# Token quarters on 32 partitions, full-width weight products and a moved gelu part in the expert stage of a decoder layer

## The diff under test

The tokens stay on the partitions on which `weights` left them: the gelu table is laid out in the same way (32 partitions per token quarter), the keys are loaded four times over, once for each quarter, and `results` multiplies 32 rows at a time. The copies and products of the weight table are then full-width, 128 partitions by 512. The key products and gelu move out of the drain: they are issued behind `scores`, and gelu stands between ScalarE's `turned(0)` and `choice(1)`. The residual comes into the output sum by an identity matmul (`carried`); the two halves of the sum over keys are added by a copy (`second_half`) and `residual`. The table of numbers for the one-hots is loaded in step 8.

```diff
+                if i == 8:
+                    sp.dma_start(iota_raw, c_iota.unsqueeze(0).to_broadcast([128, NK * T])).then_inc(iota_in, 16)
...
+            def key_out_loads():
+                v = key_out.rearrange("(i j) d -> i (j d)", i=NK)
+                for q in range(4):
+                    sp.dma_start(kout[NK * q:NK * q + NK].rearrange("p j d -> p (j d)"), v).then_inc(kout_in, 16)
...
@@ GpSimd
-                pool.wait_ge(s2["wsb_ok"], 2 * p + h + 1)
-                w = wsb[p][:, :, :, half(h)]
-                nc.gpsimd.tensor_tensor(w, w, gel[p][:, :, :, half(h)], ALU.mult).then_inc(s2["g_ok"], 1)
+                for a in range(2):
+                    pool.wait_ge(s2["wsb_ok"], 4 * p + 2 * h + a + 1)
+                    nc.gpsimd.tensor_tensor(of_chunk(p, h, a), of_chunk(p, h, a), gel_chunk(p, h, a), ALU.mult).then_inc(s2["g_ok"], 1)
...
@@ ScalarE
+            def gelu(n):
+                for ch in range(4 * n, 4 * n + 4):
+                    act.wait_ge(s2["ot_ps"], ch + 1)
+                    nc.scalar.activation(gel[:, :, 4 * ch:4 * ch + 4].rearrange("p t j -> p j t"),
+                                         bank[GEL_BANKS[ch % 4]][:, :].rearrange("p (j t) -> p j t", j=4),
+                                         ACT.Gelu).then_inc(s2["gel_ok"], 1)
...
-                if i == B + 9:
-                    gelu(0)
-                if i == B + 11:
-                    gelu(1)
...
-            def extract(p, h, quarters):
+            def moved(p, h):
                 act.wait_ge(s2["w_ps"], 2 * p + h + 1)
-                for q in quarters:
-                    for jj in range(JJ):
-                        last = copy(w_rows(wsb[p], h, q, jj), w_ps(p, h, q, jj))
-                last.then_inc(s2["wsb_ok"], 1)
+                for a in range(2):
+                    copy(of_chunk(p, h, a), w_chunk(p, h, a)).then_inc(s2["wsb_ok"], 1)
+
+            def second_half(p):
+                act.wait_ge(s2["out_ps"], p + 1)
+                copy(yh[p][:, :, :], psum[M2:2 * M2, 0:4, 0:D]).then_inc(s2["yh_ok"], 1)
...
             turned(0)
-            choice(1)
-            extract(0, 0, range(4))
+            gelu(0)
+            gelu(1)
+            choice(1, lambda: moved(0, 0))
+            moved(0, 1)
             turned(1)
-            extract(0, 1, range(4))
-            for h in range(2):
-                extract(1, h, range(0, DIRECT[0]))
+            for p in range(PAIRS):
+                second_half(p)
...
@@ VectorE
                 dve.wait_ge(s2["w_ps"], 2 * p + h + 1)
-                for q in DIRECT:
-                    for jj in range(JJ):
-                        last = nc.vector.tensor_tensor(w_rows(wsb[p], h, q, jj), w_ps(p, h, q, jj), w_rows(gel[p], h, q, jj), ALU.mult)
...
+                for a in range(2):
+                    nc.vector.tensor_tensor(of_chunk(p, h, a), w_chunk(p, h, a), gel_chunk(p, h, a), ALU.mult).then_inc(s2["g_ok"], 1)
+
+            def residual(p):
+                dve.wait_ge(s2["yh_ok"], p + 1)
+                nc.vector.tensor_tensor(yf[p][:, :, :], psum[0:M2, 0:4, 0:D], yh[p][:, :, :], ALU.add).then_inc(s2["yf_ok"], 1)
...
-                for a in range(2):
-                    last = nc.vector.bn_stats(stf[p][:, a, :], yf[p][:, a, :])
+                for q in range(4):
+                    last = nc.vector.bn_stats(stf[p][:, q, :], yf[p][:, q, :])
...
             one_hots(1)
-            dve.wait_ge(s2["gel_ok"], 4 * PAIRS)
-            residual(0, 0)
+            residual(0)
+            row_stats(0)
             gelu_weighted(1, 0)
+            last_norm(0)
             gelu_weighted(1, 1)
-            residual(0, 1)
-            row_stats(0)
-            residual(1, 0)
-            last_norm(0)
-            residual(1, 1)
+            residual(1)
             row_stats(1)
             last_norm(1)
...
@@ TensorE
+            def own_products(ch):
+                wait(pe, s2["gel_ok"], ch - 4 + 1)
+                for n in range(4):
+                    jj, j = divmod(4 * ch + n, JP)
+                    for q in range(4):
+                        last = mm(bank[GEL_BANKS[ch % 4]][NK * q:NK * q + NK, T * n:T * n + T], kin_t[:, j, NK * jj:NK * jj + NK],
+                                  x2q[:, q, :, :].rearrange("d a b -> d (a b)"), start=True, stop=True,
+                                  tile_position=(0, NK * q))
                 last.then_inc(s2["ot_ps"], 1)
...
-            OWN_AT = {B + 6: [(0, 0)], B + 7: [(0, 1)], B + 8: [(0, 2), (0, 3)], B + 10: [(1, 0), (1, 1)],
-                      B + 11: [(1, 2), (1, 3)]}
...
-            def results(p, h):
-                for j in range(JP):
-                    for a in range(2):
-                        at = T // 2 * a
-                        last = mm(bank[2 * p + h][at:at + T // 2, 0:D], wsb[p][:, j, a, half(h)], kout[:, j, :],
-                                  start=(j == 0), stop=(j == JP - 1), tile_position=(0, at))
+            def carried(p):
+                for q in range(4):
+                    mm(bank[q][0:M2, 0:D], x2q[:, q, 2 * p:2 * p + 2, :].rearrange("d a b -> d (a b)"), ident_w[:, :],
+                       start=True, stop=False)
+
+            def results(p):
+                for j in range(NK // 2):
+                    for c in range(2):
+                        for q in range(4):
+                            rows, at = slice(NK * q, NK * q + NK), M2 * c
+                            last = mm(bank[q][at:at + M2, 0:D], wsb[p][rows, NK // 2 * c + j, :], kout[rows, NK // 2 * c + j, :],
+                                      start=(c == 1 and j == 0), stop=(j == NK // 2 - 1), tile_position=(NK * q, at))
                 last.then_inc(s2["out_ps"], 1)
...
             scores(0)
             scores(1)
+            pe.wait_ge(s2["sim_ok"], 4)
+            for ch in range(4):
+                own_products(ch)
             turn(0)
-            pe.wait_ge(s2["sim_ok"], 2)
+            for ch in range(4, 8):
+                own_products(ch)
             weights(0, 0)
+            pe.wait_ge(s2["gel_ok"], 8)
             weights(0, 1)
             turn(1)
-            pe.wait_ge(s2["g_ok"], 1)
-            results(0, 0)
-            pe.wait_ge(s2["sim_ok"], 4)
+            pe.wait_ge(s2["identw_set"], 1)
+            pe.wait_ge(s2["wsb_ok"], 4)
+            carried(0)
+            pe.wait_ge(s2["g_ok"], 4)
+            results(0)
             weights(1, 0)
             weights(1, 1)
-            pe.wait_ge(s2["g_ok"], 2)
-            results(0, 1)
-            for h in range(2):
-                pe.wait_ge(s2["direct_ok"], h + 1)
-                pe.wait_ge(s2["rest_g_ok"], h + 1)
-                results(1, h)
+            pe.wait_ge(s2["yf_ok"], 1)
+            carried(1)
+            pe.wait_ge(s2["g_ok"], 8)
+            results(1)
```

More of the change, by code:

```diff
@@ L36, in decoder_layer_kernel @@
     PAIRS = OWN // 2
+    QT = T // 4
+    M2 = 2 * QT
     EPS = 1e-5
@@ L81, in decoder_layer_kernel @@
         kin_t = sb("kin_t", [D, JP, 128])
-        kout = sb("kout", [128, JP, D])
-        x2_own = sb("x2_own", [T, OWN, D])
+        kout = sb("kout", [128, NK, D])
         x2t_own = sb("x2t_own", [D, OWN, T])
+        x2q = sb("x2q", [D, 4, OWN, QT])
+        ident_w = sb("ident_w", [128, 128])
+        iota_r = sb("iota_r", [128, TOPK, T], f16)
+        iota_p = sb("iota_p", [128, NK, 2], f16)
         xstats = sb("xstats", [D, B, 6])
-        gel = [sb(f"gel{n}", [128, JP, 2, T]) for n in range(PAIRS)]
+        gel = sb("gel", [128, OWN * QT, NK])
         bmv = sb("bmv", [D, 2])
@@ L153, in decoder_layer_kernel @@
         CA = PH * TOPK
-        iota_t = sb("iota_t", [128, NK, T], f16)
         xn = pair("xn", [D, 2, T])
@@ L179, in decoder_layer_kernel @@
         wlo = pair("wlo", [CH, T], f16)
-        iota_p = sb("iota_p", [128, NK, 2], f16)
         xhot = pair("xhot", [CH, T // 2, NK, 2], f16)
@@ L184, in decoder_layer_kernel @@
         ylo = pair("ylo", [CH, T // 2, NK, 2], f16)
[L185 to L191, removed]
+        wsb = pair("wsb", [128, NK, M2])
+        yh = pair("yh", [M2, 4, D])
+        yf = pair("yf", [M2, 4, D])
+        stf = pair("stf", [M2, 4, 6])
+        mvf = pair("mvf", [M2, 4, 2])
+        vef = pair("vef", [M2, 4])
+        rstdf = pair("rstdf", [M2, 4])
+        of = yh
         ident_in, qkv_in, proj_in, lam_in_s, sub_in, keys_in, kin_in, kout_in, wq_in, gb_in, iota_in = (
@@ L212, in decoder_layer_kernel @@
                   "ssum_ok srec_ok wgt_ok tr_ps trc_ok wlo_ok xhot_ok yhot_ok yhi_ok ylo_ok w_ps wsb_ok ot_ps gel_ok g_ok "
-                  "out_ps yf_ok stf_ok direct_ok rest_g_ok mvf_ok vef_ok rstdf_ok of_ok").split()
+                  "out_ps yh_ok yf_ok stf_ok mvf_ok vef_ok rstdf_ok of_ok iota_set identw_set").split()
         s2 = {n: sem(n) for n in names2}
@@ L252, in weighted, with w_chunk, of_chunk, gel_chunk @@
                                 ALU.mult).then_inc(signal, 1)
[L254 to L263, removed]
+        GEL_BANKS = (4, 5, 2, 3)
```

(116 more changed lines are left out.)

## What the kernel has to compute

```python
x = layernorm(x + diff_attention(x, w_qkv, w_proj, ...))      # x: 32 x 128 tokens x 128
x = layernorm(x + cross_attention(x, ctx))
x = layernorm(x + experts(x, ...))

def experts(inputs, gamma, beta, w_q, keys, key_in, key_out):   # 8 heads, 32 x 32 keys, top 8
    xn = batchnorm(x) * gamma + beta          # statistics over all 32 x 128 tokens
    q = (xn @ w_q.T).reshape(b, n, 2, h, kd).transpose(2, 0, 1, 3, 4)
    sim = einsum('pbnhd,hkpd->pbnhk', q, keys)
    s, i = top_k(sim, 8)
    scores, pk = top_k(s[0][..., :, None] + s[1][..., None, :], 8)   # over the 8 x 8 sums
    idx = take(ix * 32 + iy, pk)
    o = gelu(einsum('bnd,bnhkd->bnhk', inputs, key_in[idx])) * softmax(scores)
    return einsum('bnhk,bnhkd->bnd', o, key_out[idx])
```

## Baseline

| | before |
|---|---|
| time, median of 3 (lowest to highest) | 449.19 us (448.66 to 449.47) |
| the profiled execution: its time; span of the slowest core | 447.5 us; 445.7 us |
| busy share PE / DVE / ACT / POOL | 77% / 80% / 69% / 62% |
| the chain that ended last, by engine | PE 42%, DVE 18%, DMA 14%, SPq 10%, issue 8%, ACT 5%, POOL 1% |

### Its profile

The page is one execution under the profiler, slowest core; times in us unless marked ns, Lnnn a source line. Parts: engine busy times, 40 slices in busy tenths (PEclk is TensorE's granted clock), DMA queues, the critical chain, the costliest instruction groups (busy, mean ns, idle before and its releaser), DMA issues.

```text
span 445.7 us, 12879 instructions; the slowest of 8 cores (438.7 to 445.7 us)
## 1 busy us (share of the span) xinstructions
PE 341.7 (77%) x4219; PEld 224.6 (50%) x4219; DVE 354.7 (80%) x1277; ACT 306.7 (69%) x764; POOL 276.2 (62%) x366
## 2 busy tenths in 40 slices
PE   1357879998999999999999999999989840032463
PEld 0114445564666666657666665666658610021452
DVE  5148667786999898999998999899565569994896
ACT  3216768886889988889889898977852542008971
POOL 5413245675899888889887889888894110670221
PEclk9999999998999999999999999999995895555559
DMA  3686687667754578784547584630000200000000
GB/s 84 134 172 143 129 164 163 121 136 166 127 113 95 81 130 172 108 129 87 107 98 131 126 159 86 86 82 4 4 1 1 96 1 0 1 4 3 1 4 25
DMA packets 95933, 38.73 MB, mean 87 GB/s; under 512 B 77564, under 2 KB 90876, under 8 KB 95740
## 3 DMA queue, kind: packets, MB, share of 16 engines
q1 hardware_dynamic: 95724, 37.85, 43.4%
q10 hardware_dynamic: 144, 0.07, 0.1%
HBM read 11.94 MB, written 0.26 MB: 27 GB/s over the span
## 4 chain that ended last, share of the span: by engine, by line
PE 42%; DVE 18%; DMA 14%; SPq 10%; issue 8%; ACT 5%; POOL 1%; DVEq 0%; POOLq 0%; ACTq 0%
DMA k<-qk_parts 11%; PE psum L1090 10%; PE psum L1133 8%; PE psum L1122 8%; SPq L396 7%; PE psum L1100 4%; DMA q<-nmT 3%; PE psum L1159 3%; DVE topi L904 2%; ACT wsb L527 2%; DVE nmax L768 2%; PE psum L1076 2%; DVE top L895 1%; DVE yhot L963 1%; SPq L319 1%
## 5 line engine op out<-in xcount | busy, mean ns | idle before, releaser
L768 DVE TENSOR_REDUCE nmax<-psum 128x4 f32<-128x512 f32 x256 | 169.7, 667 | 19.9 <-PE psum L1122 19.6
L576 ACT ACTIVATE p<-psum 128x512 f32<-128x512 f32 x256 | 146.3, 600 | 23.3 <-PE psum L1133 22.5
L1122 PE MATMUL psum<-kbd,q 128*128 128x512 bf16 x256 | 100.2, 394 | 16.9 <-DMA kbd<-k 11.7
L1133 PE MATMUL psum<-q,kbd 128*128 128x128 bf16 x1024 | 98.7, 219 | 11.0 <-DMA q<-nmT 9.7
L1133 PEld LDWEIGHTS psum<-q,kbd 128*128 128x128 bf16 x1024 | 76.8, 98 | 50.7 <-issue 20.1
L431 POOL TENSOR_TENSOR orstd<-ovar,neg_half 128x16 f32<-128x16 f32 x32 | 93.7, 2930 | 1.8 <-DVE ovar L841 1.5
L1090 PE MATMUL psum<-p,vp 128*32 128x256 f32 x1024 | 69.6, 389 | 0.2 <-ACT p L576 0.2
L461 POOL TENSOR_TENSOR qk_parts<-qk_rest,qk_parts 128x128 bf16<-128x128 f32 x32 | 14.6, 456 | 65.6 <-ACT qk_parts L527 65.6
L1122 PEld LDWEIGHTS psum<-kbd,q 128*128 128x128 bf16 x256 | 25.3, 99 | 57.4 <-issue 37.0
L527 ACT ACTIVATE qk_parts<-psum 128x384 bf16<-128x384 f32 x64 | 27.9, 488 | 29.9 <-PE psum L1159 29.6
L527 ACT ACTIVATE pv_s<-psum 128x512 f32<-128x512 f32 x64 | 38.3, 599 | 9.7 <-PE psum L1090 9.5
(11 more groups left out here) (151 smaller groups left out, 683.9 us busy)
## 6 DMA issues: line engine op xcount, KB each, us to landing
kbd<-k SPq DMA_DIRECT2D x128, 64.0 KB, 2.0
xT_all<-in_xT SPq DMA_DIRECT2D x4, 512.0 KB, 4.8
x_all<-in_x SPq DMA_DIRECT2D x4, 512.0 KB, 5.0
cT_all<-in_ctxT SPq DMA_DIRECT2D x4, 480.0 KB, 4.2
c_all<-in_ctx SPq DMA_DIRECT2D x4, 480.0 KB, 5.5
iota_t<-const_iota SPq DMA_DIRECT2D x1, 1024.0 KB, 4.7
k<-qk_parts SPq DMA_TRANSPOSE x32, 3.9
q<-qk_parts SPq DMA_TRANSPOSE x32, 3.5
```

The source lines that it names most:

```text
L576: nc.scalar.activation(p32[:, k, :], st_bank[k % 2][:, :], ACT.Exp, scale=SCALE).then_inc(s1["exp_ok"], 1)
L768: nc.vector.tensor_reduce(nmax[b % 2][:, MC * k:MC * k + MC], s_bank[k % 2][:, :].rearrange("q (g k) -> q g k", g=MC), AX.X, ALU.max, nega ...
L1122: mm(s_bank[k % 2][:, :].rearrange("q (g k) -> q g k", g=MC), q4[b % DEEP][:, k, :], kbd[b % DEEP][:, :, k, :], start=True, stop=True).the ...
L1133: last = mm(st_bank[k % 2][:, T * g:T * g + T], kbd[b % DEEP][:, g, k, :], q4[b % DEEP][:, k, :], start=True, stop=True)
```

## Measured

The kernel now needs 4.5% more time.

| | before | after |
|---|---|---|
| time, median | 449.47 us | 469.85 us |
| ratio after to before, 95% interval | | 1.0446, 1.0408 to 1.0484 |
| the profiled execution: time; span of the slowest core | 447.5; 445.7 us | 471.42; 468.6 us |
| last score product of the batch loop issued, median of 8 cores | 307.4 us | 323.0 us |
| batch norm done (`bbi` starts), median of 8 cores | 353.9 us | 367.1 us |

Each kernel ran five times; one execution of each was in a slower state of the chip and is left out of the ratio. The last three rows of the table are read from each core's trace. The loop grew by 15.6 us, before any of the moved work begins; from its end to the batch norm 2.4 us are gained (2.4 = 15.6 - 13.2 in the medians); the expert stage grew by 6.3 us.

The account below looks back on a forecast made before the run. The drain's chain of small steps bounds the kernel until about 358 us, then the expert stage with VectorE and ScalarE in turn. Gains 4.5 + 5 + 4 - 5 - 1 = 7.5 us give 441.7 us, between 435 and 447.

Parts of the forecast that it names:

- early loads: Batch loop: 2.5 MB more loaded early, the iota table and four copies of the output keys, costs 1 us.
- key products out of the drain: Drain: three stretches of key products, 7.1 us, leave the chain; 4.5 us counted as gain, no price behind the score products.
- pair 0's weights moved faster: Expert stage: full-width copies replace sixteen 32-partition ones (10.02 us) and nearly end VectorE's 6.49 us idle; 5 us net gain.
- tail of pair 1: End of expert stage: full-width products gain 4 us; 256 output matmuls after the last product and row operations give back 5.
- two doubts: Pair 1: GpSimd's products run beside VectorE's selection, and pair 0's results may delay its weights; within the 5 us net.
- late instructions: Tail of pair 1: output matmuls take 3.2 us if row groups overlap, more where instructions come late, as at 397 us.
- The rival: Output matmuls: 32-row ones do not overlap, both pairs pay about 10 us more, 462 us; chance of slower 0.11.

## Review

### Why the prediction was wrong

The prediction said 441.7 us, faster with a chance of 0.84; the time was 469.85. The main cause is the load of the output keys, four copies or 2 MB where the kernel before loads 0.5 MB, in the middle of the busy loop. Moved into the drain alone, it made the kernel 457.69 us, 12.2 us of the 20 us (10.5 by the ratios to the kernel before, 1.0446 and 1.0211); put alone into the kernel before, it made that one 9.5 us slower (458.05 against 448.55 us). It is not all: with this load and that of the table of numbers both late the kernel took 457.05 us, still 8.3 us more than before, where the rest of the sum had promised 8.5 us less.

The prediction summed four items. In the medians of the cores they came out so:

| | predicted | measured |
|---|---|---|
| early loads (length of the loop) | +1 us | +15.6 us |
| key products out of the drain | -4.5 us | -2.4 us |
| pair 0's weights moved faster (end of `weights` of pair 1 after the batch norm) | -5 us | +4.8 us |
| tail of pair 1 | -4 + 5 us | -4.2 + 5.5 us |

With both loads late the loop was 2.4 us longer than before instead of 15.6, so 13.2 us of the first row are the loads. Together the rows give +19.3 us.

1. "2.5 MB more is loaded early: 1 us" is the step that failed most. It set a flat price on the bytes and did not ask what is issued behind them. The loop has transposing transfers in every step, issued from the same queue, and the second one behind the keys took 8.81 us instead of 1.33; that step took 17.4 us instead of 9.0, the one behind the table of numbers 12.6 instead of 8.7.

2. The key products taken out of the drain were to give 4.5 us; from the last score product to the batch norm it was 2.4 us. Without that work the granted clock of TensorE was 0.50 in the last 19 us of the drain, where before it had fallen to 0.50 for only 10 us and was 0.69 to 0.99 in the last 14, and the batch's remaining small matmuls and the first of `scores` ran at that clock. Nothing was run to price the clock alone, so it is not shown that the clock is the reason.

3. The shorter moves of pair 0's weights were to give 5 us, with two doubts named and not priced one by one: GpSimd's products beside VectorE's selection, and pair 0's output matmuls ahead of the weights of pair 1. The copies did shrink, from 10.02 us for the first half to 1.93, but the matmuls of `weights` of pair 1 end 4.8 us later after the batch norm (78.5 us, before 73.7). First, VectorE reaches the one-hots of pair 1 1.0 us later: the scores come 1.0 us later (the first `top` 3.8 us after the batch norm, before 2.8), and GpSimd's products, now beside VectorE's selection, stretch operations of 0.2 to 0.4 us to 1.6. With those products cut to a sixteenth (and both loads late) the kernel took 452.55 instead of 457.05 us. The Trainium skill, "SBUF — State Buffer", section "SBUF: two separate sides", says that GpSimd and VectorE, the latter in a two-port mode or with two inputs from SBUF, lock a shared pair of ports for a whole instruction and that the other waits. The trace agrees in its times: two GpSimd products take 3.12 us together, and the two VectorE operations beside them 1.58 and 1.62; beside products cut to a sixteenth the same two take 0.23 and 0.22. Second, 256 output matmuls of pair 0 instead of 32 stand ahead of the weights of pair 1 in TensorE's order. With a quarter of the output matmuls (and both loads late) the weights end at 73.4 us instead of 78.2.

4. In the tail the sizes were about right: the last product starts 1.2 us after the last matmul of `weights` instead of 5.4, and from that product to the last norm it is 5.5 us longer. Of this 4.5 us are the output matmuls (from the start of the last product to that of the last output matmul 7.0 us instead of 2.5).

What the third and the fourth step share is the number of matmuls, which the sum had priced by the work in them. With both loads late, a quarter of the width left 455.0 us, a quarter of the number 444.46. In the trace TensorE runs 128 matmuls of `weights` and their 128 weight loads and then waits for the next 256 instructions, nearly 4 us from burst to burst, and the last 32 output matmuls of pair 1 come 1.2 us behind the 224 ahead of them. No wait for another engine stands between them in the program. The page after counts 39 transfers of instructions on its queue q8, 0.64 MB, or 16 KB each, before 35, and the kernel with a quarter of the output matmuls 36. The Trainium skill, "Runtime: NRT & Kernel Launch", section "Instruction fetch mechanics", says that instructions come in blocks of 16 KiB, 256 instructions, and that the cost of crossing from one to the next is mostly hidden. The blocks agree with the trace; the cost does not stay hidden here, and the measurement decides. The prediction named late instructions, from an empty stretch at 397 us in the kernel before; that stretch was in part a wait for GpSimd, whose product ended at 398.43 us.

5. The rival was that 32-row matmuls do not overlap, for 462 us. They overlap: at the full clock a stretch of 2 us holds 158 of them, where before it held 40 of four times the size, and at the clock of 0.50 it is 91 against 22. A group of 256 took about 6 us, as it ran in part at the lower clock and waited for its last instructions. The time went to that side for other reasons; that the rival's time lies nearer to the measured one is luck.

What stays open: with both loads late the batch norm still comes 1.5 us later than before (355.4 against 353.9 us, median of cores), and no run separates which of the remaining edits to the loop does that. And the kernel with a quarter of the output matmuls computes a quarter of that sum, so its 444.46 us bounds what fewer instructions can give; it is no version of the kernel.

### What to carry to other kernels

A load that is free by the DMA's mean busy share is not free if small transfers on the loop's path are issued behind it from the same queue: put it where the loop's transfers have ended, and price it by the time the next small transfer takes. When a rewrite makes each matmul smaller, count instructions as well as columns: here a stretch of tiny matmuls ran 128 of them in nearly 4 us, though the matmuls themselves took 1.2. Before work is moved to an idle GpSimd, look at what VectorE does at that moment.

### What was not expected of the hardware

With the key products gone from the thin drain, TensorE's clock no longer rose in it: 0.50 from 355 us to the end of the drain, where before it had come back to 0.69 to 0.99, and the eight records of `scores` took 6.62 us where before they took 3.67. A 2 MB load stalled the four compute engines, not only the queue: between 138 and 140 us none of PE, DVE, ACT and POOL has a record. And the number of output matmuls moved the time of other, unchanged matmuls ahead of the last ones: the weights of pair 1 ended 4.8 us earlier when three quarters of the output matmuls were left out, half of which stand ahead of them.
